# Two-layer metaformer on 8 cores: the softmax maximum from the high halves of q and k, two heads at a time in different row groups

**Profile.** How to read it: one execution, slowest core, us unless ns; L and a number is a source line. 1 busy time by engine, 2 the same in 40 slices (tenths; PEclk the granted TensorE clock), 3 DMA queues, 4 the chain that set the end, 5 groups by cost and what they waited for, 6 DMA issues and landing times. The chain is left out here.

```text
span 1553.8 us, 50132 instructions; the slowest of 8 cores (1531.0 to 1553.8 us)
## 1 busy us (share of the span) xinstructions
PE 1299.4 (84%) x22127; PEld 1023.4 (66%) x22127; DVE 906.7 (58%) x1576; ACT 831.9 (54%) x1332; POOL 772.8 (50%) x543
## 2 busy tenths in 40 slices
PE   5868999999999999977509999999548479789788
PEld 4533688779767767745308988898436268787556
DVE  3437877787878877515404444454246646466468
ACT  3312788887788888833306555565015445354134
POOL 3033488888688898843450000000642399920154
PEclk9976999999999999987759999999677899899879
DMA  4259123222322322206355676664323652521030
GB/s 113 92 161 270 39 79 111 70 66 94 97 69 71 121 69 66 88 6 217 113 186 169 222 254 226 249 228 160 89 84 81 191 106 57 121 57 30 1 94 32
DMA packets 99034, 180.55 MB, mean 116 GB/s; under 512 B 12816, under 2 KB 82080, under 8 KB 93312
## 3 DMA queue, kind: packets, MB, share of 16 engines
q1 hardware_dynamic: 91760, 115.47, 25.6%
q0 software_dynamic: 7056, 61.87, 11.3%
HBM read 129.35 MB, written 47.85 MB: 114 GB/s over the span
## 5 line engine op out<-in xcount | busy, mean ns | idle before, releaser
L934 DVE TENSOR_REDUCE part_max<-m_ps 128x1 f32<-128x512 f32 (+1 forms) x720 | 417.9, 632 | 119.0 <-PE m_ps L761 117.1
L907 ACT ACTIVATE prob<-s_ps 128x1024 f32<-128x1024 f32 x324 | 330.7, 1025 | 101.5 <-PE s_ps L780 100.7
L1017 POOL TENSOR_TENSOR prob<-prob 128x1024 f32<-128x1024 f32 x108 | 257.0, 2386 | 121.5 <-ACT prob L907 100.7
L761 PE MATMUL m_ps<-ks,qs 96*32 96x512 f16 (+1 forms) x2880 | 280.8, 373 | 14.7 <-DMA ks<-qk_scratch 12.0
L780 PE MATMUL s_ps<-qs,ks 128*32 128x256 f16 x5184 | 231.3, 275 | 16.9 <-ACT prob L907 10.1
L792 PE MATMUL acc_ps<-prob,vs 128*32 128x256 f32 x2592 | 228.3, 382 | 1.2 <-issue 0.8
L780 PEld LDWEIGHTS s_ps<-qs,ks 128*32 128x32 f16 x5184 | 174.7, 97 | 63.3 <-ACT prob L907 15.4
L1156 PE MATMUL s_ps<-qs,ks 124*32 124x192 f16 x3520 | 138.5, 253 | 37.0 <-issue 19.2
L1236 DVE TENSOR_SCALAR kept<-s_ps 128x768 f32<-128x768 f32 x110 | 105.2, 957 | 87.8 <-PE s_ps L1156 87.8
L1698 ACT ACTIVATE h<-h_ps,tile_bias 128x256 f32<-128x256 f32 x200 | 92.0, 460 | 108.7 <-PE h_ps L133 108.0
L1215 ACT ACTIVATE kept<-s_ps 128x768 f32<-128x768 f32 x110 | 89.3, 812 | 110.3 <-PE s_ps L1156 110.3
(11 more groups left out here) (265 smaller groups left out, 2620.8 us busy)
## 6 DMA issues: line engine op xcount, KB each, us to landing
raw<-in_L_ffn_W SPq DMA_DIRECT2D x24, 1024.0 KB, 9.4
w_scratch<-parts SPq DMA_DIRECT2D x16, 1024.0 KB, 5.4
x_sorted<-zero SPq DMA_DIRECT2D x5, 1280.0 KB, 12.6
rows<-x_sorted SPq DMA_DIRECT2D x25, 256.0 KB, 9.7
y_sorted<-y SPq DMA_DIRECT2D x25, 256.0 KB, 4.2
ks<-in_penalties SPq DMA_DIRECT2D x12, 504.0 KB
ks<-qk_scratch SPq DMA_DIRECT2D x9, 576.0 KB, 9.0
v_scratch<-v_tok SPq DMA_DIRECT2D x12, 384.0 KB, 2.7
```

What stands on the lines that cost most here:

```text
L761: mm = pe.matmul(m_ps[quarter * HD:(quarter + 1) * HD, n % BANKS, 0:size], qs[unit % Q_RING][0:3 * HD, h, first:first + HD], ks[unit // Q_ ...
L907: act.activation(prob[:, i % PROBS], s_ps[i % 2][:], ACT.Exp, scale=SCALE).then_inc(weighed, 1)
L934: dve.tensor_reduce(part_max[:, b, h * Q_TILES + tile, run:run + 1], m_ps[:, n % BANKS, 0:KEY_RUNS[run][1]], AX.X, ALU.max).then_inc(item_ ...
L1017: pool.tensor_tensor(prob2[:, pair % 2], prob[:, i % PROBS], prob[:, (i + 1) % PROBS], ALU.add).then_inc(paired, 1)
```

**Timings so far.**

- time before, median of 3 runs: 1562.38 us (1557.67 to 1569.91)
- span of the profiled execution, slowest core: 1553.8 us (cores 1531.0 to 1553.8)
- own time of the profiled execution: recorded as its span alone
- the maximum's products (L761), first to last: 108.6 to 646.0 us
- TensorE busy, whole span: 1299.4 us (84%)
- VectorE busy: 906.7 us (58%)
- ScalarE busy: 831.9 us (54%)
- GpSimd busy: 772.8 us (50%)

**Task.**

```python
qkv = jnp.einsum('oc,bchw->bohw', w_qkv, x).reshape(B, h, 3 * d, N)
q, k, v = jnp.split(qkv, 3, axis=2)
...
attn = jax.nn.softmax(jnp.einsum('bhdk,bhdq->bhkq', k, q) * SCALE, axis=-2)
out = jnp.einsum('bhdk,bhkq->bhdq', v, attn).reshape(B, C, H, W)
```

**Patch.** The maximum's products use 32 rows of q and k, their high halves, in place of the 96 with all three partial products. An item is now 128 queries x 512 keys of two heads: head 0 or 2 in rows 0 to 31, head 1 or 3 in rows 32 to 63, each one product with 128 columns of weights into a bank of its own. The count of these products goes from 2880 to 720; the number of reductions and their size stay. An item takes two of the three banks, and waits for both before its first product. The order of the items is by tile and keys, then by pair of heads; it was by head first. For heads 1 and 3 the halves of k are stacked in another order, so that the high half lies in rows 32 to 63.

```diff
--- before.py
+++ after.py
@@ -1,17 +1,6 @@
...
+import itertools
 from contextlib import ExitStack, contextmanager
@@ -552,11 +541,11 @@
 Q_TILES = QB // P
 
 
-PRODUCTS = [(tile, h, run) for h in range(QUAD) for tile in range(Q_TILES) for run in range(len(KEY_RUNS))]
+PRODUCTS = [(tile, run, two) for tile in range(Q_TILES) for run in range(len(KEY_RUNS)) for two in range(QUAD // 2)]
 ITEMS = len(PRODUCTS) + 1
 ITEM_LEAD = 7
 ITEM_RAMP = 8
-TURN_DELAY = 3
+TURN_DELAY = 2
 BANKS = 3
 Q_RING = 3
 PREPARED = 2 * E
@@ -606,7 +595,10 @@
     ROW_STEPS = ((1, 3), (5, 5))
     SHARE_ROWS = HW // SHARES
     items = maxima_items()
-    products_by = [sum(p is not None for _, p in items[:n + 1]) for n in range(len(items))]
+
+    bank_uses = [(n, two_head) for n, (_, product) in enumerate(items) for two_head in range(1 if product is None else 2)]
+    first_use = {n: at for at, (n, two_head) in reversed(list(enumerate(bank_uses))) if two_head == 0}
+    heads_by = list(itertools.accumulate(items[n][1] is not None for n, _ in bank_uses))
     with ExitStack() as ctx:
         ks = [core.sb(ctx, "ks", [P, QUAD, N], F16) for _ in range(GROUPS)]
         qs = [core.sb(ctx, "qs", [P, QUAD, QB], F16) for _ in range(Q_RING)]
@@ -659,7 +651,7 @@
                     sp.dma_start(qs[v % Q_RING][part * HD:(part + 1) * HD], rows).then_inc(qs_in[v % Q_RING], 16)
 
             def load_keys(g, h):
-                for part, half in enumerate((0, 1, 0)):
+                for part, half in enumerate((0, 1, 0) if h % 2 == 0 else (1, 0, 0)):
                     first = C + g * P + h * HD
                     sp.dma_start(ks[g][part * HD:(part + 1) * HD, h], qk_dram[half, first:first + HD, :]).then_inc(ks_in[g][h], 16)
 
@@ -736,32 +728,35 @@
 
         @block.tensor
         def _(pe):
+            def bank_for(use):
+
+                if use >= BANKS:
+                    unit, product = items[bank_uses[use - BANKS][0]]
+                    if product is None:
+                        pe.wait_ge(neg_ready, unit + 1)
+                    else:
+                        pe.wait_ge(item_taken, heads_by[use - BANKS])
+                return use % BANKS
+
             def item(n):
                 unit, product = items[n]
-                b = unit % 2
-                if n >= BANKS:
-
-                    before, last = items[n - BANKS]
-                    if last is None:
-                        pe.wait_ge(neg_ready, before + 1)
-                    else:
-                        pe.wait_ge(item_taken, products_by[n - BANKS])
                 if product is None:
+                    bank = bank_for(first_use[n])
                     pe.wait_ge(row_ready, unit + 1)
-                    pe.matmul(m_ps[0:QUAD * Q_TILES, n % BANKS, 0:P], row_max[:, b], ident[:], start=True, stop=True).then_inc(turned, 1)
+                    pe.matmul(m_ps[0:QUAD * Q_TILES, bank, 0:P], row_max[:, unit % 2], ident[:], start=True, stop=True).then_inc(turned, 1)
                     return
-                tile, h, run = product
+                tile, run, two = product
                 if product == PRODUCTS[0]:
                     pe.wait_ge(qs_in[unit % Q_RING], 48 * (unit // Q_RING + 1))
                 if unit % Q_UNITS == 0 and tile == run == 0:
-                    pe.wait_ge(ks_in[unit // Q_UNITS][h], 48)
+                    for h in (2 * two, 2 * two + 1):
+                        pe.wait_ge(ks_in[unit // Q_UNITS][h], 48)
                 at, size = KEY_RUNS[run]
-                for quarter in range(P // HD):
-                    first = tile * P + quarter * HD
-                    mm = pe.matmul(m_ps[quarter * HD:(quarter + 1) * HD, n % BANKS, 0:size],
-                                   qs[unit % Q_RING][0:3 * HD, h, first:first + HD],
-                                   ks[unit // Q_UNITS][0:3 * HD, h, at:at + size], start=True, stop=True)
-                mm.then_inc(item_made, 1)
+                banks = [bank_for(first_use[n] + one) for one in range(2)]
+                for one, bank in enumerate(banks):
+                    rows, h = slice(one * HD, (one + 1) * HD), 2 * two + one
+                    pe.matmul(m_ps[:, bank, 0:size], qs[unit % Q_RING][rows, h, tile * P:(tile + 1) * P],
+                              ks[unit // Q_UNITS][rows, h, at:at + size], start=True, stop=True).then_inc(item_made, 1)
 
             def scores(i):
                 unit, kt = divmod(i, KT)
@@ -927,14 +922,16 @@
                     dve.wait_ge(turned, unit + 1)
                     if unit >= 2:
                         dve.wait_ge(max_placed[(unit - 2) % Q_RING], 16 * ((unit - 2) // Q_RING + 1))
-                    dve.tensor_scalar(neg_max[:, b], m_ps[0:QUAD * Q_TILES, n % BANKS, 0:P], -1.0, None, ALU.mult).then_inc(neg_ready, 1)
+                    dve.tensor_scalar(neg_max[:, b], m_ps[0:QUAD * Q_TILES, first_use[n] % BANKS, 0:P], -1.0, None, ALU.mult).then_inc(neg_ready, 1)
                     return
-                tile, h, run = product
-                dve.wait_ge(item_made, products_by[n])
-                dve.tensor_reduce(part_max[:, b, h * Q_TILES + tile, run:run + 1], m_ps[:, n % BANKS, 0:KEY_RUNS[run][1]], AX.X,
-                                  ALU.max).then_inc(item_taken, 1)
+                tile, run, two = product
+                for one in range(2):
+                    use = first_use[n] + one
+                    dve.wait_ge(item_made, heads_by[use])
+                    dve.tensor_reduce(part_max[:, b, (2 * two + one) * Q_TILES + tile, run:run + 1], m_ps[:, use % BANKS, 0:KEY_RUNS[run][1]],
+                                      AX.X, ALU.max).then_inc(item_taken, 1)
                 if product == PRODUCTS[-1]:
-                    dve.wait_ge(item_taken, products_by[n])
+                    dve.wait_ge(item_taken, heads_by[first_use[n] + 1])
                     if unit >= 2:
                         dve.wait_ge(turned, unit - 1)
                     dve.tensor_reduce(row_max[:, b], part_max[:, b], AX.X, ALU.max).then_inc(row_ready, 1)
```

**After the run.** The edit cost 2.2% of the run time.

| | |
|---|---|
| time before, in the runs taken beside the changed kernel | 1566.14 us median |
| time after | 1597.49 us median |
| ratio after to before | 1.0224, 95% interval 1.0183 to 1.0265 |
| span of the profiled execution, slowest core | 1596.7 us (cores 1566.6 to 1596.7) |

The change made the kernel 2.2% slower, where 2% faster was forecast. Part of the experiments ran on a chip where cores 4 to 7 showed a lower granted clock in nearly every execution, with either kernel (the kernel before took 1631.36 us there); the ratio above leaves such executions out, and the experiments are compared on cores 0 to 3, whose mean granted clock was 0.90 to 0.91 in every profiled one. What is compared is one stretch of the trace, on core 0 or as the median of the four: from the first exponential to the last, 324 of them, the part of the kernel that the change acts in.

The account below looks back on a forecast made before the run. The prediction took TensorE to bound the softmax stage. From 1562 us it took 36 us, about half of TensorE's 68 us saving, and added 4 us for banks and start: 1530 us, range 1502 to 1555.

Parts of the forecast that it names:

- What bounds the stage: Softmax stage, about 109 to 650 us: TensorE sets the pace, 97.0 of 100 us busy, the others 16 to 20% behind.
- Two heads' products run side by side in different row groups: Maximum's products on TensorE: two heads in different rows share one pass, so 360 of 720 passes go.
- The way to the other side: Maximum's products: row groups don't run side by side, each head costs its own 0.21 us, no pass saved; about 1568 us.
- 68 us less for TensorE: Softmax stage: 288 wide passes at 0.21 us and 72 narrow at 0.11 us go from TensorE.
- the 36 us that the forecast kept from the 68: Softmax stage: about half the saving shortens it, as nearly half the steps take about 1.7 us on ScalarE alone.
- 4 us for the banks and the start: Loss of 4 us: TensorE waits for two of three banks, and the second item already needs all four heads' keys.
- some tenths of a microsecond: TensorE's forecast wait wherever two items stand in one step, VectorE needing 0.63 us for each bank.

**Why the prediction was wrong.**

It forecast 1530 us, 2% less, and the changed kernel took 1597.49 us, 2.2% more. Below, an item is what TensorE makes at once for the maximum and VectorE then reduces: 128 queries x 512 keys (wide) or 256, of one head before and of two heads now. The stretch is the time from the first exponential to the last, as the median of cores 0 to 3: 538.8 us before, 571.2 us with the change.

- **What bounds the stage: right.** It said that TensorE paces the softmax stage and that ScalarE and VectorE wait for it. When TensorE was made to spend more, the stage followed: with the kernel before's products for the maximum on 32 rows in place of 96 and nothing else changed, the stretch grew from 538.8 to 631.8 us.
- **Two heads' products run side by side in different row groups: right.** Two of them take 0.39 us in the timeline, what one pass took. The way to the other side that it named, that they would not, didn't happen.
- **"68 us less for TensorE": the step that failed.** It priced a pass by its neighbours of the same shape (0.21 us from one group of products to the next) and let the new shape stand between scores and values at that price. But the scores, values and sums are tiles of 128 rows x 32 columns, the new products 32 rows x 128 columns, and at each change between the two TensorE stops loading weights ahead: 117 ns more from scores to item, 100 ns more from item to the next group, 22 ns more for that group. An item of two heads costs 457 ns where two items of one head cost 436. So the 68 us were spent again at some 320 changes into the new form and out of it. Put back alone, the old products left the stretch at 569.2 us, against 571.2 with the new, and TensorE's matmuls idle for 35 us with either: nothing saved, with half of the passes gone. In the kernel before, fewer rows alone cost 93 us over 473 groups of items (0.20 us each), and one product of 128 columns in place of four of 32 cost 91 us, which shows the price apart from everything else in the change. So of the 36 us that the forecast kept from the 68 nothing came, and its reason for keeping only half, that ScalarE fills many steps, was not put to the test. The Trainium skill, TensorEngine Tiling (Array Packing), Key Properties, says that changing the tiling mode, as against only the tile, drains TensorE; the traces agree (its weight loads idle for 0.21 and 0.23 us around an item), and the two runs put about 0.2 us on one visit to another mode. The same page says that tiles work independently, which the trace agrees with too (0.39 us for two).
- **"4 us for the banks and the start": the second step that failed, and the cause of the loss.** With the passes' saving gone, what else the change brought cost some 30 us in the stretch (569.2 for 538.8 us with the old products put back) and 9 us ahead of it. An item now takes two of three banks and waits for both, so two adjacent items lie 1.26 us apart in place of 0.32. The written order puts two side by side at the start of 16 of the 18 units (a unit is 256 queries of four heads, 18 exponentials), and the time from the first exponential to the second grew there from 1.74 to 3.02 us, with the old products put back as with the new: 1.28 us in each of 16 units, 20 us of the stretch's 32. TensorE's matmuls are idle for 16 us of the stretch before and for 35 us now. With the items spread evenly over the same steps the stretch fell from 571.2 to 559.4 us and the idle time to 22; with reductions of half the length, to 559.6 us and 24. The prediction had seen the two banks, but gave "some tenths of a microsecond" without looking for where the order puts two items with nothing between them, and without following the late scores on to ScalarE, which idled for 2.00 us there.
- **The start** is 9 us later (first exponential at 143.9 for 134.5 us). Three things add up (medians of cores 0 to 3): the first item, which now waits for the keys of two heads, comes 2.5 us later; the second, which waits for those of the other two, comes 3.6 us behind the first in place of 0.4; and from the second to the product that turns the maxima into rows it takes 26.2 us in place of 22.5. In that last part each wide item came 1.45 us behind the last, though two reductions take 1.29 us on VectorE, as the rows of the changed kernel on core 0 show; before, VectorE reduced there without a pause. With reductions of half the length this part took 21.6 us.

```profile
108.63 0.61 PE L758 MATMUL m_ps<-ks,qs 32*128 32x512 f16 x2 [2.21 <-DMA ks<-qk_scratch]
110.08 0.61 PE L758 MATMUL m_ps<-ks,qs 32*128 32x512 f16 x2 [0.84 <-DVE part_max L931]
111.53 0.61 PE L758 MATMUL m_ps<-ks,qs 32*128 32x512 f16 x2 [0.84 <-DVE part_max L931]
```

Here the granted clock was at the lower of its two levels, 1.2 GHz (0.50 in the window from 100 to 130 us), TensorE's pair took 0.61 us, and with two banks of three wanted at once VectorE and TensorE wait for each other in turn (0.17 and 0.84 us an item).

The main cause of the outcome: the passes that were taken away came back as the price of changing the tiles' shape (569.2 against 571.2 us with old and new products), so nothing stood against the rest of the change, above all the coupling of each item to two of three banks, which made the loss: the stretch grew by 32 us, 20 of them at the start of 16 units, where two items are adjacent, and it starts 9 us later.

What stays open: both kernels with evenly spread items were still some 20 us over before, with either products. They still take two banks at once, hold the scores back by a whole item of two heads, and have the new order of the items, with the turn of the maxima at another place in it; these were not tried apart, and no run gave the items a fourth bank. Nor is it explained why, behind the stretch, cores 0 to 3 took 15 us less and cores 4 to 7 12 us more.

**What to carry to other kernels.**

Small products of another tile shape are not free guests between others: here each visit to another shape cost about 0.2 us, as much as a 512-column pass, so a packing that saves one pass per visit saves nothing. Keep one shape, or gather many such products in one visit: inside a group of them the price was not paid (227 ns from item to item in place of 220), though no run tried a whole kernel gathered so. When a work item grows to take two of three buffers, look in the written order for the places where two items are adjacent, and price the wait there by the consumer's whole time, with what it holds up behind it.

**What the runs showed of the hardware.**

- A product on 32 rows x 32 columns, one on 96 x 128 and one on 32 x 128 all cost nearly the same when they stand between tiles of 128 x 32: 0.11 to 0.12 us ahead and about 0.10 us behind. Between products of 96 x 32 and of 128 x 32 nothing was lost (216 to 220 ns for a 512-column pass).
- The price shows as idle time of the weight loads, 0.21 us ahead of the item and 0.23 us behind it. Often it stands with no releaser ("issue"), but on core 7 of the changed kernel 204 times with VectorE as the releaser (0.21 us each), so by its name alone it passes for a wait. TensorE's matmuls seem busy throughout: in the kernel before with 32-row products TensorE was busy for 100.00 of 100 us, while VectorE's share fell from 80.16 to 69.80 us and ScalarE's from 80.50 to 64.82:

```profile
400.00:500.00 100.00, 100.00 (x1938) 45.18 (x1934) 69.80 (x122) 64.82 (x75) 66.49 (x47) 1.00 0.17 53
```

- Two products in different row groups (rows 0 to 31 and 32 to 63) into two banks cost TensorE no more than one: what follows starts 318 ns behind the two, and 310 to 320 ns behind a single product of 96 x 128, all of 512 columns.
